# A transposed second load of the input, and the first layer norm folded into weights, an epsilon and a value scale

**Profiler page.** How to read it: one execution, slowest core, us unless ns; L and a number is a source line. 1 busy time by engine, 2 the same in 40 slices (tenths; PEclk the granted TensorE clock), 3 DMA queues, 4 the chain that set the end, 5 groups by cost and what they waited for, 6 DMA issues and landing times.

```text
span 673.3 us, 23426 instructions
## 1 busy us (share of the span) xinstructions
PE 550.8 (82%) x7519; PEld 473.6 (70%) x7519; DVE 424.6 (63%) x1700; ACT 370.5 (55%) x1170; POOL 345.8 (51%) x536
## 2 busy tenths in 40 slices
PE   3899999999999999987657669888887878887860
PEld 1578887777878777875537569777787778776850
DVE  5788898898989988883554226355444454544452
ACT  4467776666757766651246437455554555554530
POOL 3333346667776666763343381435455444556355
PEclk9999999999999999995756779899899899999895
DMA  7333333233332222222111223334444443443333
GB/s 215 67 72 74 71 81 96 65 82 82 69 72 46 53 45 53 53 48 62 33 54 44 65 67 96 99 114 135 115 120 126 111 123 102 126 122 107 103 107 82
DMA packets 126310, 58.20 MB, mean 86 GB/s; under 512 B 54000, under 2 KB 121712, under 8 KB 126192
## 3 DMA queue, kind: packets, MB, share of 16 engines
q1 hardware_dynamic: 117424, 39.03, 23.3%
q0 software_dynamic: 8192, 16.79, 8.6%
q10 hardware_dynamic: 576, 0.88, 0.4%
HBM read 28.15 MB, written 24.58 MB: 78 GB/s over the span
## 4 chain that ended last, share of the span: by engine, by line
PE 69%; another core or an unknown queue 9%; issue 8%; ACT 5%; DMA 3%; DVE 2%; POOL 2%; SPq 1%; ACTq 1%; POOLq 0%; DVEq 0%
PE chb L727 16%; PE pv L581 7%; PE chb L639 6%; PE pm L592 5%; PE pp L752 5%; PE pp L661 5%; PE pv L752 4%; PE chb L630 4%; PE chb L626 3%; PE tp L744 2%; PE tp L684 2%; POOL ga L1368 2%; PE tp L554 2%; PE tp L560 2%
## 5 line engine op out<-in xcount | busy, mean ns | idle before, releaser
L1368 POOL DMA_INDIRECT ga<-expert_out,row_all x128 | 122.3, 955 | 137.1 <-DVE yb L1257 83.9
L1297 POOL DMA_INDIRECT expert_in<-xn,slot_r x128 | 126.9, 992 | 121.5 <-DVE slot_r L921 96.5
L727 PE MATMUL chb<-xbT,wcur 128*128 128x128 f32 x1144 | 162.4, 288 | 0.0
L727 PEld LDWEIGHTS chb<-xbT,wcur 128*128 128x128 f32 x1144 | 150.6, 205 | 0.0
L1250 DVE TENSOR_TENSOR hT<-sil,chb 128x256 f32<-128x256 f32 x143 | 60.1, 420 | 114.2 <-ACT sil L507 86.3
L507 ACT ACTIVATE sil<-chb 128x256 f32<-128x256 f32 x143 | 54.9, 384 | 124.2 <-PE chb L727 57.2
L417 ACT ACTIVATE pT<-chb 128x512 f32<-128x512 f32 x128 | 77.1, 602 | 69.8 <-PE chb L639 59.5
L938 DVE TENSOR_REDUCE mx<-chb 128x8 f32<-128x512 f32 x128 | 86.7, 685 | 18.0 <-PE chb L639 13.9
L524 ACT COPY wcur<-wgu 128x512 f32 x143 | 89.9, 629 | 5.6 <-issue 5.3
L744 PE MATMUL tp<-ident,xb 128*128 128x128 f32 x143 | 42.5, 297 | 48.9 <-issue 38.6
L581 PEld LDWEIGHTS pv<-vext,pT 128*64 128x64 f32 x1984 | 68.1, 140 | 13.8 <-issue 13.3
(11 more groups left out here) (140 smaller groups left out, 1051.1 us busy)
## 6 DMA issues: line engine op xcount, KB each, us to landing
xb<-expert_in SPq DMA_DIRECT2D x143, 64.0 KB
expert_out<-yb SPq DMA_DIRECT2D x71, 128.0 KB
xa<-x SPq DMA_DIRECT2D x16, 256.0 KB
out<-oo SPq DMA_DIRECT2D x31, 128.0 KB
qk<-qk SPq DMA_DIRECT2D x64, 48.0 KB
wgu<-w_gu SPq DMA_DIRECT2D x16, 128.0 KB
expert_in<-xn,slot_r POOLq DMA_INDIRECT x128
ga<-expert_out,row_all POOLq DMA_INDIRECT x128
```

Of the source, the lines that this page charges most:

```text
L727: last = nc.tensor.matmul(chb[:, b % 4, n * P:(n + 1) * P], wcur[:, b % 3, n * P:(n + 1) * P], xbT[:, b % 4, :], start=True, stop=True)
L1297: nc.gpsimd.indirect_dma_start(xs_dram, bass.IndirectOffsetOnAxis(ap=slot_r[:, q % 4, 2 * v + k:2 * v + k + 1], axis=0), xn2[:, t % 16, :] ...
L1368: nc.gpsimd.indirect_dma_start(ga[:, q % 2 * TPS + v, j, :], None, ys_dram[0:min(blocks, LIVE) * P, :], bass.IndirectOffsetOnAxis(ap=row_a ...
```

**Timings so far.**

| what | value |
|---|---|
| time, median of 3 runs | 566.21 us (562.92 to 570.49) |
| span of the profiled execution | 673.3 us |
| TensorE busy (share of span) | 550.8 us (82%) |
| VectorE busy | 424.6 us (63%) |
| ScalarE busy | 370.5 us (55%) |
| GpSimd busy | 345.8 us (51%) |
| chain that ended last: TensorE's share | 69% |
| mean granted TensorE clock | 0.918 |

**Task.**

```python
x = x + attn(_layernorm(x))        # eps 1e-5
x = x + ffn(_layernorm(x))

# attn: q (16 heads of 8), k and v (4 heads of 8)
q, k, v = h @ Wq.T, h @ Wk.T, h @ Wv.T
q, k = _rms_norm(q), _rms_norm(k)  # per head, eps 1e-6
q, k = rotary(q) * q_gain, rotary(k)
att = softmax(q @ k.T / sqrt(8))   # causal, window of 32 tokens
y = pair_mix(att @ v)
out = y @ Wo.T

# ffn: 8 experts, top 2 by a sparsemixer, width 256
out = sum_e dense_w[:, e] * ((silu(x @ w_gate[e].T) * (x @ w_up[e].T)) @ w_down[e].T)
```

**Patch.** The host also passes the input transposed (`xT`), and each sequence of it is loaded to `xTs` in two alternating buffers. Once, at the start, TensorE multiplies the projection weights with a centring matrix (identity minus 1/128), and ScalarE copies the result to `wp`, so that a projection of the raw input is that of the input less its mean. The projection takes its tile straight from `xTs`. The remaining factor, the reciprocal deviation, leaves q and k through their rms norm, whose epsilon becomes one per token (`eb1`, the variance plus 1e-5, times 8e-6), and is applied to v in ScalarE's copy. The transpose of `xh` and the copy that makes `xh` are gone; the copy to `xyT` covers at most two tiles; the projection stands ahead of the wait for that copy.

```diff
-        for_proj = ((ident, ident_in), (wp, w_proj))
+        for_proj = ((centre, centre_in), (wpr, w_proj), (ident, ident_in))
...
+            def load_xT(q):
+                sp.dma_start(xTs[:, q % 2, :], xT[:, q * SEQ:(q + 1) * SEQ]).then_inc(xT_in[q % 2], 16)
...
+                q = group(s, L_XT + 1)
+                if q is not None and q + 2 < SEQS:
+                    sp.wait_ge(proj_done, (q + 1) * TPS)
+                    load_xT(q + 2)
...
             load_x(0)
+            load_xT(0)
             load_x(1)
+            load_xT(1)
...
+            act.wait_ge(centred, 1)
+            nc.scalar.copy(wp[:, :], pp[:, 0:PF]).then_inc(wp_ok, 1)
...
-                live = [n for n, lag in enumerate((L_XT, L_TY, L_TX2)) if tile(s, lag) is not None]
+                live = [n for n, lag in ((1, L_TY), (2, L_TX2)) if tile(s, lag) is not None]
...
-                    nc.scalar.activation(lnr[:, r, :], ss[:, r, :], ACT.Ln, bias=HD * RMS_EPS).then_inc(act_ln, 1)
-
-                t = tile(s, L_XH)
-                if t is not None:
-                    q, v = t // TPS, t % TPS
-                    act.wait_ge(nb1_ok, q + 1)
-                    wait(act, batch_done, batches(t - 4 + L_XT))
-                    nc.scalar.activation(xh[:, t % 4, :], xa[:, t, :], ACT.Identity, scale=rs1[:, q % 2, v:v + 1],
-                                         bias=nb1[:, q % 2, v:v + 1]).then_inc(xh_ok, 1)
+                    act.wait_ge(eb1_ok, q + 1)
+                    nc.scalar.activation(lnr[:, r, :], ss[:, r, :], ACT.Ln, bias=eb1[:, q % 2, v:v + 1])\
+                      .then_inc(act_ln, 1)
...
-                    nc.scalar.copy(vtok[:, t % 8, :], pp[:, 2 * HF:PF]).then_inc(v_ok, 1)
+                    q, v = t // TPS, t % TPS
+                    act.wait_ge(rstd1, 2 * (q + 1))
+                    nc.scalar.activation(vtok[:, t % 8, :], pp[:, 2 * HF:PF], ACT.Identity,
+                                         scale=rs1[:, q % 2, v:v + 1]).then_inc(v_ok, 1)
...
+            nc.tensor.matmul(pp[:, 0:PF], centre[:, :], wpr[:, :], start=True, stop=True).then_inc(centred, 1)
...
-                if tx is not None:
-                    pe.wait_ge(xh_ok, tx + 1)
-                    last = nc.tensor.transpose(tp[:, 0:P], xh[:, tx % 4, :], ident[:, :])
...
+                t = tile(s, L_XT)
+                if t is not None:
+                    q, v = t // TPS, t % TPS
+                    if v == 0:
+                        pe.wait_ge(xT_in[q % 2], (q // 2 + 1) * 16)
+                    wait(pe, t12_ok, t)
+                    wait(pe, v_ok, t)
+                    nc.tensor.matmul(pp[:, 0:PF], xTs[:, q % 2, v * P:(v + 1) * P], wp[:, :], start=True, stop=True)\
+                      .then_inc(proj_done, 1)
+
                 if batches(s) > batches(s - 1):
                     pe.wait_ge(xyT_ok, batches(s))
-
-                t = tile(s, L_XT)
-                if t is not None:
-                    wait(pe, t12_ok, t)
-                    nc.tensor.matmul(pp[:, 0:PF], xyT[:, s % 2, 0:P], wp[:, :], start=True, stop=True)\
-                      .then_inc(proj_done, 1)
...
+            def scaled_eps(q):
+
+                par = q % 2
+                dve.wait_ge(ln1_stats, (TPS + 1) * (q + 1))
+                wait(dve, act_ln, (q - 1) * TPS)
+                nc.vector.tensor_scalar(eb1[:, par, :], mv1[:, par, :, 1], LN_EPS, HD * RMS_EPS, ALU.add, ALU.mult)\
+                  .then_inc(eb1_ok, 1)
...
-                    shift(q, mv1, rs1, nb1, rstd1, nb1_ok)
+                    scaled_eps(q)
```

More of the change, by code:

```diff
@@ L50 @@
 assert NBA % U == 0 and NB % U == 0 and NBA <= P and MOST <= 2 * PAD and KF == WIN and QF == P
-(L_XH, L_XT, L_RMS, L_TR, L_S, L_MAX, L_ST, L_EXP, L_PV) = (5, 6, 7, 8, 9, 10, 11, 12, 13)
+(L_XT, L_RMS, L_TR, L_S, L_MAX, L_ST, L_EXP, L_PV) = (6, 7, 8, 9, 10, 11, 12, 13)
 (L_TY, L_XN2, L_TX2, L_RT, L_RANK, L_SCAT) = (14, 19, 20, 20, 23, 27)
@@ L83, in batches @@
 def batches(s):
-    return min(max(s - L_XT + 1, 0), NT + L_TX2 - L_XT)
+    return min(max(s - L_TY + 1, 0), NT + L_TX2 - L_TY)
 def scores(s):
@@ L134, in run, with kernel_body @@
     return link
-def kernel_body(nc, x, w_proj, rope, gain, wo_self, wo_pair, mix_self, mix_pair, w_router,
-                w_gu, w_dn, ident_in, eyes_in, masks_in, selg_in, tri_in, region_in, cells_in, out):
+def kernel_body(nc, x, xT, w_proj, rope, gain, wo_self, wo_pair, mix_self, mix_pair, w_router,
+                w_gu, w_dn, ident_in, eyes_in, masks_in, selg_in, centre_in, tri_in, region_in, cells_in, out):
     xs_dram = nc.dram_tensor("expert_in", (BASE * P, DIM), F32, kind="Internal").ap()
@@ L151, in sem @@
             return ctx.enter_context(nc.semaphore(name))
-        wp = sb("wp", [P, PF])
+        wp, wpr, centre = sb("wp", [P, PF]), sb("wpr", [P, PF]), sb("centre", [P, P])
         tab = sb("tab", [P, TPS, 2, RF])
@@ L171, in kernel_body @@
         st1, mv1 = sb("st1", [P, TPS, 6]), sb("mv1", [P, 2, TPS, 2])
-        ln1, rs1, nb1 = sb("ln1", [P, 2, TPS]), sb("rs1", [P, 2, TPS]), sb("nb1", [P, 2, TPS])
+        ln1, rs1, eb1 = sb("ln1", [P, 2, TPS]), sb("rs1", [P, 2, TPS]), sb("eb1", [P, 2, TPS])
         st2, mv2 = sb("st2", [P, TPS, 6]), sb("mv2", [P, 2, TPS, 2])
         ln2, rs2, nb2 = sb("ln2", [P, 2, TPS]), sb("rs2", [P, 2, TPS]), sb("nb2", [P, 2, TPS])
-        xh, xyT = sb("xh", [P, 4, DIM]), sb("xyT", [P, 2, TX])
+        xTs, xyT = sb("xTs", [P, 2, SEQ]), sb("xyT", [P, 2, TX])
         sq, ss = sb("sq", [P, 4, RF]), sb("ss", [P, 4, RF // HD])
@@ L235, in kernel_body @@
         rec_ok, acc_ok = sem("rec_ok"), sem("acc_ok")
-        ln1_stats, rstd1, nb1_ok, act_ln = sem("ln1_stats"), sem("rstd1"), sem("nb1_ok"), sem("act_ln")
+        ln1_stats, rstd1, eb1_ok, act_ln = sem("ln1_stats"), sem("rstd1"), sem("eb1_ok"), sem("act_ln")
         ln2_stats, rstd2, nb2_ok = sem("ln2_stats"), sem("rstd2"), sem("nb2_ok")
-        xh_ok, batch_done, xyT_ok, proj_done = sem("xh_ok"), sem("batch_done"), sem("xyT_ok"), sem("proj_done")
+        centred, wp_ok = sem("centred"), sem("wp_ok")
+        xT_in = [sem(f"xT_in{n}") for n in range(2)]
+        batch_done, xyT_ok, proj_done = sem("batch_done"), sem("xyT_ok"), sem("proj_done")
         v_ok, t12_ok, ss_ok, rms_ok = sem("v_ok"), sem("t12_ok"), sem("ss_ok"), sem("rms_ok")
@@ L438, in step @@
                 if t is not None:
-                    r = t % 4
+                    r, q, v = t % 4, t // TPS, t % TPS
                     act.wait_ge(ss_ok, t + 1)
-                    nc.scalar.activation(lnr[:, r, :], ss[:, r, :], ACT.Ln, bias=HD * RMS_EPS).then_inc(act_ln, 1)
-                t = tile(s, L_XH)
-                if t is not None:
-                    q, v = t // TPS, t % TPS
-                    act.wait_ge(nb1_ok, q + 1)
-                    wait(act, batch_done, batches(t - 4 + L_XT))
-                    nc.scalar.activation(xh[:, t % 4, :], xa[:, t, :], ACT.Identity, scale=rs1[:, q % 2, v:v + 1],
-                                         bias=nb1[:, q % 2, v:v + 1]).then_inc(xh_ok, 1)
+                    act.wait_ge(eb1_ok, q + 1)
+                    nc.scalar.activation(lnr[:, r, :], ss[:, r, :], ACT.Ln, bias=eb1[:, q % 2, v:v + 1])\
+                      .then_inc(act_ln, 1)
                 t = tile(s, L_RMS)
@@ L543, in _ @@
             pe.wait_ge(c_proj, len(for_proj) * 16)
+            nc.tensor.matmul(pp[:, 0:PF], centre[:, :], wpr[:, :], start=True, stop=True).then_inc(centred, 1)
             def transposes(s, turned):
-                tx, ty, t2 = tile(s, L_XT), tile(s, L_TY), tile(s, L_TX2)
+                ty, t2 = tile(s, L_TY), tile(s, L_TX2)
                 last = None
@@ L683, in products @@
                     pe.wait_ge(max_ok, 2 * t + 2)
+                    wait(pe, stm_ok, t)
                     nc.tensor.transpose(tp[:, TX:TX + P], mx[:, t % 4, :, :].rearrange("p c n -> p (c n)"),
@@ L696, in _ @@
             for s in range(S_MOE):
+                if s == L_XT:
+                    pe.wait_ge(wp_ok, 1)
                 if s == L_S:
@@ L1392, in _layouts @@
     return {
-        "x": a["L0_attn_x"].reshape(TOK, DIM),
+        "x": a["L0_attn_x"].reshape(TOK, DIM), "xT": a["L0_attn_x"].reshape(TOK, DIM).T,
         "w_proj": np.concatenate([low, high, wv]).T,
@@ L1433, in _constants @@
         "ident_in": np.eye(P, dtype=f),
+        "centre_in": (np.eye(P) - 1.0 / P).astype(f),
         "eyes_in": np.tile(np.eye(WIN), (CH, 4)).astype(bfloat16),
```

**After the run.** The kernel now needs 0.74% less time.

| | before | after |
|---|---|---|
| time, median of 14 runs each, run together | 563.5 us (561.81 to 570.49) | 559.78 us (556.14 to 562.58) |
| ratio after / before, 95% interval | | 0.9926 (0.9907 to 0.9945) |

A forecast was written before the change was run, and what follows sets the result against it. It took TensorE to set the steady loop's pace: some 60 steps at 0.35 us give 21 us, the start 1 us; VectorE and its round trips take back about a third, leaving some 14 us: 552 us, range 542 to 563.

The forecast's parts named there:

- first term: Steady loop on TensorE, which sets the pace: the normalised tile's transpose leaves every step, counted as 0.15 us.
- The wait in front of the projection: Steady loop: projection moved ahead of the wait for ScalarE's copy covers 8.1 us idle before about 41 projections, 0.2 us each.
- The transpose: Each step's chain on TensorE: removed transpose stands with 0.26 us, the one behind costs 0.11; 0.15 us counted as gained.
- VectorE taking back a third: Steady loop: VectorE, with 0.6 us slack a step, and its TensorE round trips take back about a third, leaving some 14 us.
- The start: Start of the kernel: projection no longer waits for the statistics, but the value copy still does; 1 us counted as gained.
- The transposed loads bringing gaps: Queue shared with small key copies: 14 loads, each one more 2.92 us gap, cost 41 us, about 586 us; slower by over 2%: 0.07.

**Why the prediction was wrong.**

Forecast was a gain of 14 us, to 552 us; it was 0.74% of 563.5 us, some 4 us. The direction and the mechanism of its first term were right: TensorE sets the pace of the 60-odd steps, and a transpose less on it shortens each one. The main cause of the measured gain is that slot alone. A step takes 4.22 us on TensorE with two transposes and 4.33 us with three, and with one idle transpose put back into the changed kernel the time was 1.0008 of the kernel before (0.9983 to 1.0033), against 0.9926 (0.9907 to 0.9945) without it.

Term by term:

- **The wait in front of the projection, 0.2 us a step, 12 us in all: the step that failed.** In the steady loop it doesn't exist. It was read from a trace whose span, 673.3 us, was 110 us longer than the timed runs. A second trace of the same kernel, with a span of 559.3 us, has 0.0 us of idle time in front of the projections' 80 matmul instructions between 100 and 300 us, where the first had 8.1 us. With the projection put back behind the wait the changed kernel took 0.9915 of the time before, no more than without. The first trace could have told: between 60 and 100 us its TensorE ran undisturbed, and there the idle time was 0.0 us as well.
- **The transpose, forecast 0.15 us in 60 steps, 9 us: mis-sized.** The distance between two transposes in a row is 0.11 us, the figure of the one behind; the first one's extra (0.16 us to the next, 0.26 us in the chain) passes on to its successor. The prediction saw that whichever comes first costs more, and yet counted part of the extra as gained. 55 steps gave 0.096 us each, 5.3 us. The Trainium skill, in "TensorE: Matmul & The Clock Gate", Part 4 (PE-mode transpose), gives about 275 ns for a transpose in one kernel, beside a figure for bfloat16; the float32 records here have about that length (0.27 to 0.33 us), but in an unbroken row the next one starts 0.11 us later, and that distance is what a removed one gives back.
- **VectorE taking back a third, 7 us: not so.** It has far less room than the first trace showed (busy 48.2 us of 50, not 43.7), but it doesn't set the step: with its statistics cut from 0.28 to 0.17 us each, 32 steps of the changed kernel took 135.7 us instead of 136.3 us, and the whole kernel 0.9918 of the time before instead of 0.9926. This deduction brought the forecast nearer by luck: without it the sum would have given 544 us.
- **The start, forecast 1 us gained: the wrong sign.** 1.3 us are lost up to the ninth tile (turned at 44.3 us, not 43.0 us). The new loads stand ahead of the rope's gain table, which lands at 10.0 us instead of 8.2 us, and the first tile is turned 1.2 us late; the fifth is still 1.1 us late, and its scores, which wait for a small copy of its keys, start at 33.37 us instead of 31.75 us. TensorE also reached its fast rate later in the trace of the changed kernel, but that isn't what counts: in the traces of two variants of it (the layer norms' statistics cut to 16 features; one idle transpose put back into each step that had three) the rate was fast several us sooner, and TensorE stood idle 1.6 and 1.7 us for that copy and began the scores at 32.82 and 33.27 us. This is read from traces; a run with the identity and the second transposed sequence loaded later brought the first tile forward by only 0.3 us (14.38 instead of 14.69 us, against 13.53 us before the change), so it couldn't test it.
- **The transposed loads bringing gaps, the way to a slower kernel: in the steady loop they didn't.** The queue carries 43.22 MB instead of 39.03 MB. TensorE's waits for the small key copies between 60 and 280 us are 1.1 us in all, against 0.8 us before. Only at the start is one key copy some 0.5 us slower, and whether the transposed loads make it so wasn't tried.

The measured terms add up: 5.3 us less 1.3 us is 4.0 us, the lead of the changed kernel at the last tile's rope (278.4 against 282.4 us), with one trace of each kernel; what follows there varies by some 3 us from trace to trace. That the 110 us of the first trace were put in by the profiler is inferred from its span and its gaps of unknown origin; what the profiler did there wasn't tried.

**What to carry to other kernels.**

Hold the span of a trace against the timed runs first; where it is much longer, read terms only from a stretch in which the limiting engine runs without a break, and see whether a wait shows up there too. On an engine that never pauses, a removed instruction gives back the amount by which its row gets shorter (here 0.11 us), not its duration (0.33 us), its piece of the chain (0.26 us) or even its own distance to the next one (0.16 us), and a wait moved off its path gives nothing if it had already been covered. Sparing work on an engine beside it was worth nothing here, even on VectorE at 97% busy, because no wait for it stood in front of the limiting engine. Where two traces of a start differ, look at every trace of that start before naming a cause: the nearest difference, here TensorE's slow rate, can hide behind a wait that would have been there anyway.

**What the runs showed of the hardware that wasn't expected.**

When TensorE reaches its fast rate differs from execution to execution of nearly the same start. Up to 35 us the changed kernel and the four variants of it that were traced give TensorE the same matmuls. In three of these five traces the projection of 192 columns takes 1.01 us up to some 26.8 us and 0.59 us only from 32.3 to 32.8 us on. In the other two (with the statistics cut, and with one transpose put back from 35 us on) it takes 0.59 us at 30.4 and 30.8 us, and the scores at 28.25 and 28.65 us already take 0.60 us, where those at 29.09 us in the trace of the changed kernel take 1.07 us. The two traces of the kernel before have 0.59 us at 26.6 and 27.3 us. So a single trace with a later fast rate doesn't show that the missing transposes caused it. The windows print a granted clock of 1.00 for this stretch in all of them; only the durations show it.

The rate can also fall back. In the trace with the transpose put back, the granted clock was 0.50 between 36 and 40 us, which is the 1.2 GHz level, and a projection there took 1.01 us. Before it fell, TensorE had stood idle for 1.68 us up to 33.27 us; the trace with the statistics cut has a pause of 1.62 us at the same place, and there the clock didn't fall.

An engine can be busy for 48.7 us of 50 and still not set the pace: less work on VectorE changed neither the step nor the time.
